# Down products of an FFN in high and low float32r parts for 12 of 14 tiles

**Trace summary.** How to read it: one execution, slowest core, us unless ns; L and a number is a source line. 1 busy time by engine, 2 the same in 40 slices (tenths; PEclk the granted TensorE clock), 3 DMA queues, 4 the chain that set the end, 5 groups by cost and what they waited for, 6 DMA issues and landing times.

```text
span 358.8 us, 5677 instructions
## 1 busy us (share of the span) xinstructions
PE 335.8 (94%) x2085; PEld 285.2 (79%) x2085; DVE 244.8 (68%) x399; ACT 183.1 (51%) x429; POOL 180.6 (50%) x146
## 2 busy tenths in 40 slices
PE   7899999999989999999999999999966887999996
PEld 6799999999968777677777667699965766889962
DVE  2837454856679868778785454664999999758820
ACT  4444533336366675476558746255999777030000
POOL 1364657579217763798399357790055777100000
PEclk9999999999999999999999999999989999999999
DMA  7734401200077359799947798994007000095000
GB/s 261 256 101 144 145 6 58 74 0 2 0 211 197 106 152 292 235 158 254 369 162 220 271 312 289 307 378 181 2 0 236 2 0 2 0 271 199 2 0 29
DMA packets 26253, 52.79 MB, mean 147 GB/s; under 512 B 3025, under 2 KB 18513, under 8 KB 25714
## 3 DMA queue, kind: packets, MB, share of 16 engines
q1 hardware_dynamic: 23920, 47.84, 43.2%
q10 hardware_dynamic: 2306, 4.59, 3.9%
HBM read 52.16 MB, written 0.26 MB: 146 GB/s over the span
## 4 chain that ended last, share of the span: by engine, by line
PE 74%; DVE 13%; issue 7%; DMA 2%; ACT 2%; POOL 1%; SPq 0%; DVEq 0%; ACTq 0%; POOLq 0%
PE bank L1003 16%; PE bank L1005 15%; PE bank L1004 15%; DVE dBu L931 8%; PE bank L1322 7%; PE bank L1039 4%; PE bank L1064 4%; PE bank L1303 3%; DMA w_raw<-in_wv 2%; PE bank L1028 2%; PE bank L1189 2%; PE bank L1198 1%; DVE dBu L938 1%; PE bank L1010 1%; PE bank L1105 1%
## 5 line engine op out<-in xcount | busy, mean ns | idle before, releaser
L855 DVE TENSOR_TENSOR PL<-bank,PH 128x512 fp32r<-128x512 f32 x68 | 46.4, 687 | 24.2 <-ACT bank L585 20.8
L584 ACT ACTIVATE PH<-bank 128x512 fp32r<-128x512 f32 x68 | 40.7, 599 | 42.7 <-PE bank L1005 42.6
L793 DVE TENSOR_REDUCE part_max<-bank 128x2 f32<-128x512 f32 (+1 forms) x72 | 44.0, 655 | 3.5 <-PE bank L1039 3.3
L498 POOL TENSOR_TENSOR dBu<-B_b,du 128x2048 f32<-128x2048 f32 x6 | 27.2, 4530 | 33.8 <-DVE dBu L938 33.8
L585 ACT ACTIVATE bank<-bank 128x512 f32<-128x512 f32 x68 | 40.3, 593 | 0.0
L1291 PE MATMUL bank<-dBu,ident 128*128 128x128 f32 x256 | 32.6, 287 | 8.1 <-DVE dBu L938 7.9
L1291 PEld LDWEIGHTS bank<-dBu,ident 128*128 128x128 f32 x256 | 31.0, 201 | 9.4 <-DVE dBu L938 9.0
L460 POOL TENSOR_SCALAR HH<-c_raw 128x1024 fp32r<-128x1024 f32 x7 | 19.4, 2772 | 34.6 <-PE bank L1005 21.7
L660 ACT ACTIVATE bank<-delta,a_par 128x127 f32<-128x127 f32 x112 | 33.1, 350 | 6.8 <-DVE dBu L931 6.7
L931 DVE TENSOR_TENSOR_SCAN dBu<-bank,dBu 128x1024 f32<-128x1024 f32 x14 | 31.3, 2271 | 0.0
L1003 PE MATMUL bank<-PH,VH 128*97 128x512 f32 (+1 forms) x70 | 30.0, 429 | 0.0
(11 more groups left out here) (174 smaller groups left out, 784.2 us busy)
## 6 DMA issues: line engine op xcount, KB each, us to landing
c_raw<-in_ctx SPq DMA_DIRECT2D x8, 512.0 KB, 4.5
w_gate<-in_gate_w SPq DMA_DIRECT2D x4, 896.0 KB, 6.2
w_up<-in_up_w SPq DMA_DIRECT2D x4, 896.0 KB, 10.0
w_raw<-in_wq SPq DMA_DIRECT2D x4, 768.0 KB, 4.9
WO<-in_wo SPq DMA_DIRECT2D x4, 768.0 KB, 10.5
w_dn<-in_down_w SPq DMA_DIRECT2D x3, 768.0 KB, 8.3
w_inu<-in_w_in ACTq DMA_DIRECT2D x1, 2048.0 KB, 13.9
w_out<-in_w_out SPq DMA_DIRECT2D x2, 768.0 KB, 6.2
```

The lines of the kernel that those rows point to most:

```text
L498: pool.tensor_tensor(dBu[i % 3][:], B_b[:], du[:, i:i + 1, :].to_broadcast([P, N, T]), ALU.mult).then_inc(q["dBu_pool"], 1)
L584: act.activation(PH[s % NP][:], scores[s % 3][:, :], ACT.Exp, scale=SCALE)
L793: last = dve.tensor_reduce(part_max[:, 2 * m:2 * m + 2, j], bk[:, 0:2 * w].rearrange("p (g t) -> p g t", g=2), AX_X, ALU.max)
L855: dve.tensor_tensor(PL[s % NP][:], scores[s % 3][:, :], PH[s % NP][:].bitcast(F32), ALU.subtract).then_inc(q["pl_ok"], 1)
```

**Old kernel.**

- median of 3 executions: 361.39 us (361.07 to 361.6)
- profiled execution: its time / its span: 360.63 us / 358.8 us
- busy over the span: TensorE / VectorE / ScalarE / GpSimd: 94% / 68% / 51% / 50%
- granted TensorE clock, mean: 0.995
- FFN (318 us to the end): gate and up, mean of a float32 pass of 128 columns (L1322): 276 ns gate, 275 ns up
- FFN: down products (L1303), mean of a float32 pass of 512 columns: 592 ns, 28 passes for 14 tiles
- FFN: ScalarE Silu 128 x 512 (L706): 598 ns each, 3 of them and one of 256 columns

**Task.**

```python
def dequantize(imatrix, scales, zeros, group_size, out_dtype):
    rs = jnp.repeat(scales, group_size, axis=0)
    rz = jnp.repeat(zeros, group_size, axis=0)
    return ((imatrix.astype(rs.dtype) - rz.astype(rs.dtype)) * rs).astype(out_dtype)
gate = jax.nn.silu(jnp.dot(x, gate_proj))      # 512 -> 1792
up = jnp.dot(x, up_proj)                       # 512 -> 1792
return jnp.dot(gate * up, down_proj)           # 1792 -> 512
```

**Modification.** The h of tiles 0 to 11 and their down weights are each rounded to float32r (high, by ScalarE) and the rest is kept as float32r too (low, by VectorE). TensorE then makes three float32r products for each of these tiles instead of one float32 product. Tiles 12 and 13 stay whole. The low parts overwrite w_dn and h_T; the high parts go to space that is free by then. The last two rows of zeros and scales get slots of their own (14 and 15) in place of slots 1 and 2 again. VectorE's zero_units are spread between the new operations.

```diff
@@ homes, slots
+        homes += [at(o, f"rows_last{i}", [P, 2, D], I32) for i, o in enumerate((q_at + 4096, kl_at + KD * I * 4 + D * 4))]
-        slots += [1, 2] + list(range(4, 14)) + [1, 2]
+        slots += [1, 2] + list(range(4, 16))
+        h_H = at(scan_at + 8 * ZB, "h_H", [P, SPLIT, T], F32R)
+        h_L = at(r_at + 2 * GI * T * 4, "h_L", [P, IT, T], F32R)
+        w_dnL = at(vh_at, "w_dnL", [P, IT - 1, D], F32R)
@@ ScalarE
+            def weight_high(i):
+                act.wait_ge(q["deq_dve"], i + 1)
+                act.activation(down_high(i), w_dn[:, i, :], ACT.Copy).then_inc(q["wd_high"], 1)
+            weight_high(0)
+            weight_high(1)
             for m in range(ffn_groups()):
                 act.wait_ge(q["gate_filled"], m + 1)
                 ...
                 act.activation(f_sig[m % 2][:, 0:n], banks[2 * (m % 2)][:, 0:n], ACT.Silu).then_inc(q["fs_a"], 1)
+                if GI * m < SPLIT:
+                    weight_high(GI * m + 2)
+                    weight_high(GI * m + 3)
+                    act.wait_ge(q["h_part"], m + 1)
+                    act.activation(h_H[:, GI * m:GI * m + GI, :], h_T[:, GI * m:GI * m + GI, :],
+                                   ACT.Copy).then_inc(q["h_high"], 1)
+                    for i in range(GI * m + 4, min(GI * m + 6, SPLIT)):
+                        weight_high(i)
@@ VectorE
+            def weight_low(i):
+                dve.wait_ge(q["wd_high"], i + 1)
+                dve.tensor_tensor(down_low(i), w_dn[:, i, :], down_high(i).bitcast(F32),
+                                  ALU.subtract).then_inc(q["wd_low"], 1)
             for m in range(ffn_groups()):
+                if whole:
+                    weight_low(GI * m)
+                    zero_unit()
+                    weight_low(GI * m + 1)
+                    zero_unit()
                 dve.wait_ge(q["fs_a"], m + 1)
-                for _ in range(4 if m < ffn_groups() - 1 else 0):
-                    zero_unit()
                 dve.wait_ge(q["up_filled"], m + 1)
                 dve.tensor_tensor(hs, f_sig[m % 2][:, 0:n], banks[2 * (m % 2) + 1][:, 0:n],
                                   ALU.mult).then_inc(q["h_part"], 1)
+                if whole:
+                    weight_low(GI * m + 2)
+                    zero_unit()
+                    dve.wait_ge(q["h_high"], m + 1)
+                    tiles = h_T[:, GI * m:GI * m + GI, :]
+                    dve.tensor_tensor(h_L[:, GI * m:GI * m + GI, :], tiles, h_H[:, GI * m:GI * m + GI, :].bitcast(F32),
+                                      ALU.subtract).then_inc(q["h_low"], 1)
+                    weight_low(GI * m + 3)
+                    zero_unit()
@@ TensorE, down(m)
                 for i in range(GI * m, min(GI * m + GI, IT)):
                     first, last = i == 0, i == IT - 1
+                    if i < SPLIT:
+                        pe.wait_ge(q["wd_low"], i + 1)
+                        pe.wait_ge(q["h_low"], m + 1)
+                        mm3(banks[5][:, :], h_H[:, i, :], h_L[:, i, :], down_high(i), down_low(i), first, False)
+                        continue
                     pe.wait_ge(*scaled(units.index(("down", i, 0))))
```

More of the change, by code:

```diff
@@ L38 @@
 LATE = 14
+SPLIT = 12
 FIRST = 8
@@ L184, in build @@
         assert ffn.at <= rows_at
+        h_H = at(scan_at + 8 * ZB, "h_H", [P, SPLIT, T], F32R)
+        assert scan_at + 8 * ZB + SPLIT * T * 4 <= rows_at
+        h_L = at(r_at + 2 * GI * T * 4, "h_L", [P, IT, T], F32R)
+        w_dnL = at(vh_at, "w_dnL", [P, IT - 1, D], F32R)
+        w_dnH = [at(o, f"w_dnH{i}", [P, D], F32R)
+                 for i, o in enumerate((zs, q_at, *(scan_at + 2 * ZB * i for i in range(4)), *(vl_at + 2 * ZB * i for i in range(6))))]
         pairs = [pair(f"bank{i}") for i in range(4)]
@@ L194, in build @@
             "x_in wk_in wv_in wo_in0 wo_in1 wout_in winu_in wing_in wing_late wx_in par_in ctx_in0 ctx_in1 wq_in0 wq_in1 "
-            "zs_in0 zs_in1 zs_in2 zs_in3 zs_in4 zs_in5 zs_in6 zs_in7 zs_in8 zs_in9 zs_in10 zs_in11 zs_in12 zs_in13 wgate_in wup_in wdn_in out_done "
+            "zs_in0 zs_in1 zs_in2 zs_in3 zs_in4 zs_in5 zs_in6 zs_in7 zs_in8 zs_in9 zs_in10 zs_in11 zs_in12 zs_in13 zs_in14 zs_in15 wgate_in wup_in wdn_in out_done "
             "consts pads stat_ok rstd_ok xn_ok wk_split wv_split ctx_split wraw_free wq_free raw_free "
@@ L201, in build @@
             "bb_filled bb_act bb_dve zero_ok dA_ok dBu_dve dBu_pool scan_ok yc_ok yc_pool y_filled x_new y2_ok y2_used x2_ok "
-            "gate_filled up_filled fs_a h_part down_filled fin_ok act_seq dve_seq"
+            "gate_filled up_filled fs_a h_part h_high h_low wd_high wd_low down_filled fin_ok act_seq dve_seq"
         ).split()
@@ L306, in scales_at, with down_high, down_low @@
             return homes[slots[u]][:, 1, :].bitcast(F32)
+        def down_high(i):
+            return w_dnH[i][:]
+        def down_low(i):
+            return w_dnL[:, i, :]
         def scaled_by_dve(u):
@@ L984, in _ @@
             zero_unit()
+            def weight_low(i):
+                dve.wait_ge(q["wd_high"], i + 1)
+                dve.tensor_tensor(down_low(i), w_dn[:, i, :], down_high(i).bitcast(F32),
+                                  ALU.subtract).then_inc(q["wd_low"], 1)
             for m in range(ffn_groups()):
                 n = min(GI, IT - GI * m) * T
+                whole = GI * m < SPLIT
+                hs = h_T[:, GI * m:GI * m + n // T, :].rearrange("p i t -> p (i t)")
+                if whole:
[3 more added lines that the diff above has]
+                    zero_unit()
                 dve.wait_ge(q["fs_a"], m + 1)
-                hs = h_T[:, GI * m:GI * m + n // T, :].rearrange("p i t -> p (i t)")
-                for _ in range(4 if m < ffn_groups() - 1 else 0):
-                    zero_unit()
                 dve.wait_ge(q["up_filled"], m + 1)
```

**Predicted.** TensorE was taken to bound the kernel: 0.16 us off each of 12 tiles gives 1.9 us, less perhaps a few tenths for changes between product kinds, with VectorE keeping ahead. Forecast 359.5 us, range 358.8 to 361.0 us.

**Outcome.** Faster: a run takes 0.63% less time than it did.

The changed kernel takes 359.19 us (median of 6 executions, 357.99 to 359.75) against 361.23 us for the kernel before (median of 6). The ratio is 0.9937 with a 95% interval of 0.992 to 0.9954, so it is faster by 2.04 us, about 0.6%. The forecast was 359.5 us in a range of 358.8 to 361.0 us.

The account below looks back on a forecast made before the run.

Parts of the forecast that it names:

- three float32r products of 512 columns cost TensorE less than one float32 product: Down products: each product adds 0.23 to 0.24 us, a tile about 0.70 us, saving 0.16 us on each of 12 tiles.
- TensorE bounds this stretch: From 318.4 to 355.65 us the chain of waits is only TensorE's products; down products take 12.04 us of it.
- VectorE has its 31 us of work done in time: VectorE's work from 318.2 us, near 31 us, ends near 349.5 us, keeping 1.5 to 2.5 us ahead of TensorE.
- A few tenths for changes between the two kinds of product: On TensorE, switching between float32 and float32r products may cost a few tenths of a us.
- The strongest way to the other side: ScalarE-VectorE hand-overs stretch VectorE's chain by 4 us or more, last down products wait: about 362.5 us; chance of slower 0.08.

**Why the prediction was right.**

The forecast was 359.5 us, and 359.19 us were measured, 2.04 us less than the 361.23 us before.

- **The main cause: three float32r products of 512 columns cost TensorE less than one float32 product.** The forecast was 0.70 us for 0.86 us a tile, 1.9 us for 12 tiles. In the chain of waits a float32 product is two passes of 0.43 us (8.60 us for 20 passes before) and a float32r product one of 0.23 us, so a tile takes 0.69 us after the change and all down products 10.04 us instead of 12.04. Why a float32 pass takes almost twice as long at the same granted clock of 1.00 isn't shown. With all the split work left in place but a single float32 product a tile, the FFN stretch took 37.28 us, exactly as in the kernel before, and the kernel 0.9997 of its time (0.9965 to 1.0029). With 8 split tiles in place of 12 the stretch took 35.93 us, and with 12 it takes 35.29: 0.17 us a tile in both.
- **TensorE bounds this stretch, before and after.** Right: it has no wait in the 35.29 us. With the third product left out of each tile it ended 2.36 us sooner, which couldn't be if VectorE set the pace.
- **VectorE has its 31 us of work done in time, 1.5 to 2.5 us ahead.** Right: it ended the last low part of h 2.2 us before TensorE came to it. With VectorE held up by 5.04 us in the last split group TensorE came to that group 3.00 us later, so 2.04 us had been to spare. But the terms don't add up to the stated 31 us: 18.6 us for the 14 units, 19 operations of 0.65 us and a wait of 1 us are 32 us, and the end would be near 350.1 us, not 349.5. VectorE did take 31.00 us (318.75 to 349.75, with a wait of 1.08 us), since an added operation was followed by the next after 0.60 us and the last product, of two tiles, took 0.41. So the margin came out in part by luck, two slips against each other of under a microsecond each; the unit's 1.33 us was read rightly, from the starts in the timeline.
- **A few tenths for changes between the two kinds of product.** Not there: the first float32r product after gate and up adds 0.23 us like the others, the whole tiles behind them 1.73 us against 1.72 us for two tiles before.
- **The strongest way to the other side: VectorE late by 4 us or more, for about 362.5 us.** It didn't happen, and the price left something out. When VectorE was held up by 5.04 us the kernel took 1.006 of the time before (1.0032 to 1.0089), 363.4 us on the base of 361.23, and its FFN stretch grew by 4.84 us. Only 3.00 us of that were waiting. The first product behind the wait cost 0.24 us more, and the granted clock, which fell to 0.50 after 1.40 us of work, cost 1.60 us. The price had no term for what comes after a wait. Whether a delay of just 4 us would also lower the clock isn't shown.

**What to carry to other kernels.**

Where float32 products of 512 columns bound a stage and other engines have idle time in it, splitting both sides into float32r high and low parts took 0.69 us a tile instead of 0.86; the gain is small, so the split itself must stay wholly off the path. Reckon the helping engine by the starts of its operations in the timeline, operation by operation, up to the moment at which each group is needed; here the margin was 2 us of 31. And price a miss with more than the wait: a TensorE that had stood for 3.01 us went on at the full clock for 1.40 us and then fell to half of it, which cost 1.60 us beside the wait.

**What the runs showed of the hardware that was not expected.**

- A wait of 3.01 us on TensorE, in a stretch that was otherwise busy throughout, was followed by 1.40 us at a granted clock of 1.00 and only then by products at half pace (0.43 us instead of 0.23), at 0.50. From 355.43 to 357.99 us all was at 0.50; in the last 2.09 us of the stretch the mean was 0.86. A wait of 0.12 us, in the run that made two products a tile, was not followed by this: its clock stayed at 1.00. Both waits cost 0.24 us on the work right behind them.
- Executions of the kernel before differ by more than this change gives, and the slowest have the lowest mean granted clock. Of 25 on one chip the three with a mean of 0.995 took 361.01 to 361.13 us, the three with 0.98 took 363.74 to 365.03. In the profiled pair the clock differed in the scan stage (0.81 against 1.00 in 9 us of it), ahead of the changed work; what sets it there isn't shown. The gain was therefore read from the FFN stretch, where the clock was 1.00 in both.
